# Attention with a distance penalty: two heads below each other in one output product, divided by row sums sent through DRAM

## The edit

ScalarE now copies only partitions 64 to 127 of the bank (`copy_upper`), and VectorE adds the other half to it (`fold`), writing 64 partitions of `y`: an even head its first 64, an odd head its last 64. One output product then serves two heads, against 128 rows of Wo. As the heads of a pair have different row sums, the division moves in front of the product: VectorE inverts the sums (`invert`, step 2 of the next head), the reciprocals go to DRAM in query order and come back spread over 64 partitions (`send_recip`), and VectorE multiplies `y` by them (`scale`, steps 6 and 7 of the even heads that follow). X then takes a plain sum of 128x512.

```diff
     for half, W in enumerate((I["L2_attn_Wq"], I["L2_attn_Wk"])):
-        cols = slice(half * AD, (half + 1) * AD)
-        sp.dma_start(G.wqk[k][:, cols], W[:, head]).then_inc(G.loaded[k], 16)
-        sp.dma_start(G.wo[k][cols, :], I["L2_attn_Wo"][head, :]).then_inc(G.loaded[k], 16)
+        sp.dma_start(G.wqk[k][:, half * AD:(half + 1) * AD], W[:, head]).then_inc(G.loaded[k], 16)
+
+
+def fetch_pair(sp, I, G, r):
+    k, at = r % PAIR_SLOTS, r % (AH // 2) * P
+    sp.dma_start(G.wo[k][:, :], I["L2_attn_Wo"][at:at + P, :]).then_inc(G.wo_loaded[k], 16)
...
-                for u in range(3, HEADS):
-                    wait(sp, o_added, (u - 3) * 2)
-                    fetch_head(sp, I, G, u)
+                def send_recip(u):
+                    rows = slice(u % 2 * AD, (u % 2 + 1) * AD)
+                    wait(sp, r_done, u + 1)
+                    sp.dma_start(recips[u].rearrange("(t p) -> p t", p=P), recip[u % 2][:, :],
+                                 allow_slow_non_contiguous=True).then_inc(r_sent, 16)
+                    wait(sp, r_sent, 16 * (u + 1))
+                    wait(sp, y_scaled, u // 2 * 2)
+                    sp.dma_start(along[rows, :], recips[u].partition_broadcast(AD)).then_inc(r_loaded, 16)
+
+                for u in range(HEADS):
+                    if u + 3 < HEADS:
+                        wait(sp, p_ready, u * 2)
+                        fetch_head(sp, I, G, u + 3)
+                    send_recip(u)
+                    if u % 2 == 0 and u + 4 < HEADS:
+                        wait(sp, o_added, u)
+                        fetch_pair(sp, I, G, u // 2 + 2)
...
-                def output(u, c):
-                    wait(pe, y_copied, u * 2 + c + 1)
-                    wait(pe, o_added, u * 2 + c)
-                    if c:
-                        wait(pe, low_done, min(HEADS, u + 3) * 2)
+                def output(r, c):
+                    wait(pe, wo_loaded[r % PAIR_SLOTS], 16 * (r // PAIR_SLOTS + 1))
+                    wait(pe, y_scaled, r * 2 + c + 1)
+                    wait(pe, o_added, r * 2 + c)
+                    if not c:
+                        wait(pe, low_done, min(HEADS, r * 2 + 4) * 2)
                     for t in range(TPC):
-                        mm = pe.matmul(p_x[:, t * P:(t + 1) * P], y[c][:, t * P:(t + 1) * P], wo[u % SLOTS][:, :],
+                        mm = pe.matmul(p_x[:, t * P:(t + 1) * P], y[c][:, t * P:(t + 1) * P], wo[r % PAIR_SLOTS][:, :],
                                        start=True, stop=True)
                     mm.then_inc(o_ready, 1)
...
-                        elif s == 1 and u:
-                            output(u - 1, 0)
+                        elif s == 1 and u > 2 and u % 2:
+                            output((u - 3) // 2, 1)
                         elif s == 2:
...
-                        elif s == 7 and u:
-                            output(u - 1, 1)
+                        elif s == 7 and u and u % 2 == 0:
+                            output(u // 2 - 1, 0)
+                output(HEADS // 2 - 1, 1)
...
-                def copy_result(u, c):
+                def copy_upper(u, c):
                     wait(act, pv_done, u * 4 + c * 2 + 2)
-                    wait(act, o_ready, (u - 1) * 2 + c + 1)
-                    act.copy(y[c][:, :], p_y[:, :]).then_inc(y_copied, 1)
+                    wait(act, y_copied, (u - 1) * 2 + c + 1)
+                    act.copy(upper[c][:, :], p_y[AD:P, :]).then_inc(upper_done, 1)
 
...
-                def add_output(u, c):
-                    if c == 0:
-                        wait(dve, x_done, (u + 1) * TPB)
-                        dve.reciprocal(recip[u % 2][:, :], sums[u % 2][:, :]).then_inc(r_done, 1)
-                        wait(dve, r_done, u + 1)
-                    wait(dve, o_ready, u * 2 + c + 1)
-                    wait(dve, o_added, u * 2 + c)
-                    for t in range(TPC):
-                        tile = u // AH * TPB + c * TPC + t
-                        ins = dve.scalar_tensor_tensor(out=X[:, tile, :], in0=p_x[:, t * P:(t + 1) * P],
-                                                       scalar=recip[u % 2][:, c * TPC + t:c * TPC + t + 1],
-                                                       in1=X[:, tile, :], op0=ALU.mult, op1=ALU.add)
-                    ins.then_inc(o_added, 1)
+                def fold(u, c):
+                    rows = slice(u % 2 * AD, (u % 2 + 1) * AD)
+                    wait(dve, upper_done, u * 2 + c + 1)
+                    wait(dve, o_ready, (u // 2 - 1) * 2 + c + 1)
+                    dve.tensor_tensor(y[c][rows, :], p_y[0:AD, :], upper[c][:, :], ALU.add).then_inc(y_copied, 1)
+
+                def invert(u):
+                    wait(dve, x_done, (u + 1) * TPB)
+                    wait(dve, r_sent, 16 * (u - 1))
+                    dve.reciprocal(recip[u % 2][:, :], sums[u % 2][:, :]).then_inc(r_done, 1)
+
+                def scale(r, c):
+                    wait(dve, r_loaded, 16 * 2 * (r + 1))
+                    wait(dve, y_copied, r * 4 + 3 + c)
+                    dve.tensor_tensor(y[c][:, :], y[c][:, :], along[:, c * CH:(c + 1) * CH], ALU.mult).then_inc(y_scaled, 1)
+
+                def add_output(r, c):
+                    first = r * 2 // AH * TPB + c * TPC
+                    wait(dve, o_ready, r * 2 + c + 1)
+                    wait(dve, o_added, r * 2 + c)
+                    dve.tensor_tensor(X[:, first:first + TPC, :], X[:, first:first + TPC, :],
+                                      p_x[:, :].rearrange("p (t d) -> p t d", d=D), ALU.add).then_inc(o_added, 1)
 
...
-                        if s == 1 and u:
-                            add_output(u - 1, 0)
+                        if s == (0 if u == HEADS else 2) and u:
+                            invert(u - 1)
+                        if s in (1, 5) and u:
+                            fold(u - 1, s // 4)
+                        if s == 1 and u > 2 and u % 2:
+                            add_output((u - 3) // 2, 1)
                         elif s == 4 and u + 1 < HEADS:
                             low_parts(u + 1, 0)
                         elif s == 6 and u + 1 < HEADS:
                             low_parts(u + 1, 1)
-                        elif s == 7 and u:
-                            add_output(u - 1, 1)
+                        if s >= 6 and u and u % 2 == 0:
+                            scale(u // 2 - 1, s - 6)
+                        if s == 7 and u and u % 2 == 0:
+                            add_output(u // 2 - 1, 0)
...
-                        elif u == HEADS and s == 2:
-                            wait(dve, o_added, HEADS * 2 - 1)
-                            norm.count_group(dve, 2)
-                wait(dve, o_added, HEADS * 2)
+                wait(dve, o_added, HEADS - 1)
+                norm.count_group(dve, 2)
+                add_output(HEADS // 2 - 1, 1)
+                wait(dve, o_added, HEADS)
```

More of the change, by code:

```diff
@@ L1902 @@
 SLOTS = 4
+PAIR_SLOTS = 3
 class HeadWeights:
@@ L1910, in __init__ @@
         self.wqk = [S.sb(f"wqk{k}", [P, 2 * AD]) for k in range(SLOTS)]
-        self.wo = [S.sb(f"wo{k}", [P, D]) for k in range(SLOTS)]
+        self.wo = [S.sb(f"wo{k}", [P, D]) for k in range(PAIR_SLOTS)]
         self.v_loaded = S.sem("v_loaded")
         self.loaded = [S.sem(f"loaded{k}") for k in range(SLOTS)]
+        self.wo_loaded = [S.sem(f"wo_loaded{k}") for k in range(PAIR_SLOTS)]
 def fetch_head(sp, I, G, u):
@@ L1928, in fetch_first_heads @@
         fetch_head(sp, I, G, u)
+    for r in range(2):
+        fetch_pair(sp, I, G, r)
 def alibi_attention_mixer(nc, C, I, G, X, xn, xnT):
@@ L1956, in alibi_heads @@
     with Stage(nc, "mix2_h") as S:
-        Wv, wqk, wo, v_loaded, loaded, dist = G.Wv, G.wqk, G.wo, G.v_loaded, G.loaded, C.dist
+        Wv, wqk, wo, v_loaded, loaded, wo_loaded, dist = G.Wv, G.wqk, G.wo, G.v_loaded, G.loaded, G.wo_loaded, C.dist
         V = [S.sb(f"V{k}", [P, HC, TPB, AD]) for k in range(2)]
@@ L1967, in alibi_heads @@
         turned = [S.sb(f"turned{c}", [P, TPB, CH]) for c in range(2)]
+        upper = [S.sb(f"upper{c}", [AD, CH]) for c in range(2)]
         y = [S.sb(f"y{c}", [P, CH]) for c in range(2)]
+        along = S.sb("along", [P, SEQ])
+        recips = nc.dram_tensor("mix2_recips", [HEADS, SEQ], F32, kind="Internal")
         p_s = [S.ps(f"p_s{k}", [P, SEQ]) for k in range(2)]
@@ L1979, in alibi_heads @@
         pv_done, y_copied, r_done = S.sem("pv_done"), S.sem("y_copied"), S.sem("r_done")
+        upper_done, y_scaled, r_sent, r_loaded = S.sem("upper_done"), S.sem("y_scaled"), S.sem("r_sent"), S.sem("r_loaded")
         o_ready, o_added = S.sem("o_ready"), S.sem("o_added")
@@ L1987, in value_bank, with added_before @@
             return p_x if n in EARLY or n >= TPB else p_y
+        def added_before(u):
+            return (u - 1) // 2 * 2
         with nc.Block() as block:
@@ L2029, in project @@
                     if c == 0:
```

(18 more changed lines are left out.)

## What the kernel has to compute

```python
def _L2_attn_ref(x, ln_gamma, ln_beta, Wq, Wk, Wv, Wo):
    ...
    xn = layer_norm(x, ln_gamma, ln_beta)
    ...
    att = jnp.einsum('bhid,bhjd->bhij', q, k) / DIM_HEAD ** 0.5
    att = att + alibi_bias(S, N_HEADS)[None]
    p = jax.nn.softmax(att, axis=-1)
    out = jnp.einsum('bhij,bhjd->bhid', p, v)
    out = out.transpose(0, 2, 1, 3).reshape(B, S, INNER)
    return out @ Wo
```

## Baseline

| what | value |
|---|---|
| time, median of 3 (lowest to highest) | 2338.32 us (2337.72 to 2340.63) |
| profiled execution: its own time, its span | 2338.98 us, 2337.2 us |
| busy over the span: TensorE, VectorE, ScalarE, GpSimd | 86%, 68%, 56%, 21% |
| bias tables of the heads (32), first and last begun | 1043.9 us, 1858.1 us |
| last output product of the stage begun | 1918.9 us |

### One profiled run, no edit

How to read it: one execution, slowest core, us unless ns; L and a number is a source line. 1 busy time by engine, 2 the same in 40 slices (tenths; PEclk the granted TensorE clock), 3 DMA queues, 4 the chain that set the end, 5 groups by cost and what they waited for, 6 DMA issues and landing times. The chain is left out here.

```text
span 2337.2 us, 38622 instructions
## 1 busy us (share of the span) xinstructions
PE 2010.1 (86%) x13837; PEld 1334.5 (57%) x13837; DVE 1582.2 (68%) x3143; ACT 1305.3 (56%) x2478; POOL 490.2 (21%) x555
## 2 busy tenths in 40 slices
PE   5766574899999983779999999999999987997999
PEld 3555461333333323656666666666666656987888
DVE  6796355888888833557777777777777766557545
ACT  5205242577777761456666666666666656443443
POOL 2001344111221213532222222222223202001000
PEclk8987686799999995879999999999999998998899
DMA  8000114011111001100000000000000004000000
GB/s 179 0 1 1 46 44 141 18 29 29 29 29 34 25 3 45 45 19 3 6 5 5 6 6 8 5 5 5 5 6 8 3 1 127 1 1 1 1 1 19
DMA packets 74089, 55.25 MB, mean 24 GB/s; under 512 B 24591, under 2 KB 65615, under 8 KB 73775
## 3 DMA queue, kind: packets, MB, share of 16 engines
q1 hardware_dynamic: 70542, 46.08, 7.5%
q0 software_dynamic: 2496, 5.13, 0.7%
q10 hardware_dynamic: 864, 1.57, 0.2%
HBM read 37.51 MB, written 13.93 MB: 22 GB/s over the span
## 5 line engine op out<-in xcount | busy, mean ns | idle before, releaser
L2233 DVE CUSTOM_DVE_ANT_0 mix_h_weights<-mix_h_p_s,mix_h_bias 128x1024 f32<-128x1024 f32 x256 | 313.2, 1224 | 223.1 <-PE mix_h_p_s L2065 172.2
L1739 ACT ACTIVATE mix_a_e<-mix_a_p_e 128x512 f32<-128x512 f32 (+3 forms) x768 | 328.2, 499 | 131.2 <-PE mix_a_p_e L1691 125.3
L2180 ACT ACTIVATE mix_h_weights<-mix_h_weights,mix_h_neg_max 128x1024 f32<-128x1024 f32 x256 | 294.8, 1152 | 93.2 <-DVE mix_h_neg_max L2233 93.0
L2065 PE MATMUL mix_h_p_s<-mix_h_k,mix_h_q 128*128 128x512 f32 x1024 | 332.9, 447 | 3.0 <-POOL mix_h_k L2009 3.0
L1767 DVE TENSOR_REDUCE mix_a_part_max<-mix_a_p_s 128x2 f32<-128x1024 f32 (+1 forms) x256 | 282.8, 1153 | 24.2 <-PE mix_a_p_s L1667 15.1
L2065 PEld LDWEIGHTS mix_h_p_s<-mix_h_k,mix_h_q 128*128 128x128 f32 x1024 | 180.8, 189 | 152.5 <-issue 128.2
L2076 PE MATMUL mix_h_p_t<-ident,mix_h_weights 128*128 128x128 f32 x2048 | 265.6, 273 | 0.3 <-DVE mix_h_turned L2242 0.3
L2076 PEld LDWEIGHTS mix_h_p_t<-ident,mix_h_weights 128*128 128x128 f32 x2048 | 239.0, 140 | 35.8 <-issue 0.8
L2093 PE MATMUL mix_h_p_y<-mix_h_turned,mix_h_V 128*64 128x512 f32 x1024 | 247.8, 605 | 0.0
L2172 ACT COPY mix_h_turned<-mix_h_p_t 128x512 f32<-128x512 f32 x256 | 149.8, 585 | 168.8 <-PE mix_h_p_t L2076 167.3
L1691 PE MATMUL mix_a_p_e<-mix_qs,mix_ks 50*128 50x512 bf16 (+3 forms) x768 | 186.2, 331 | 16.3 <-ACT mix_a_e L1739 10.6
(11 more groups left out here) (583 smaller groups left out, 3595.8 us busy)
## 6 DMA issues: line engine op xcount, KB each, us to landing
ffn_raw<-in_L_ffn_W_dram SPq DMA_DIRECT2D x8, 512.0 KB, 7.2
mix_qs<-mix_q SPq DMA_DIRECT2D x32, 96.0 KB
mix_ks<-mix_k SPq DMA_DIRECT2D x32, 96.0 KB
mix_qs<-mix_q SPq DMA_DIRECT2D x32, 64.0 KB
mix_ks<-mix_k SPq DMA_DIRECT2D x32, 64.0 KB
ffn_wo<-in_L_attn_Wo_dram SPq DMA_DIRECT2D x64, 32.0 KB, 1.9
ffn_wg<-in_L_ffn_Wg_dram SPq DMA_DIRECT2D x4, 512.0 KB, 8.7
ffn_wu<-in_L_ffn_Wu_dram SPq DMA_DIRECT2D x4, 512.0 KB, 8.1
```

Source lines behind the costliest of these rows:

```text
L1739: act.activation(e[:, (m * NG + n) % 3, j % 2 * 2 + j // 2, 0:w], p_e[at % 3][:, 0:w], ACT.Exp).then_inc(e_done, 1)
L2065: mm = pe.matmul(slot[:, keys], q1[u % 2][:, queries], k[u % 2][:, keys], start=(part == 0), stop=stop, skip_group_check=True)
L2180: act.activation(weights[g % 3][:, :], weights[g % 3][:, :], ACT.Exp, bias=neg_max[:, g % 4:g % 4 + 1], scale=-1.0, accum_out=sums[u % 2][ ...
L2233: dve.tensor_tensor_reduce(weights[g % 3][:, :], p_s[t % 2][:, :], bias[u % 2][:, at:at + SEQ], 1.0, 3.0e38, ALU.add, ALU.min, neg_max[:, ...
```

## A guess before measuring

TensorE was taken to bound the heads, with slack on VectorE: 2338.3 - 28.5 (output matmuls removed) + 2 (VectorE's load and fold) + 4 (end of the stage) = 2315.8 us; predicted 2316 us, range 2309 to 2330.

## Timing with the edit

About level: a run takes 0.46% more time than it did.

| what | before | after |
|---|---|---|
| time, median of 6 | 2338.51 us | 2349.14 us (2347.78 to 2353.12) |
| ratio, 95% interval | | 1.0046 [1.0033, 1.0059] |
| profiled execution: its time, its span | 2338.98, 2337.2 us | 2353.12, 2351.4 us |
| first bias table of the stage begun | 1043.9 us | 1051.3 us |
| first row extremum of the stage to its last (starts) | 854.8 us | 852.9 us |

The kernel became slower by 0.46%. The profiled execution of after was the slowest of its six and reached the stage 7.4 us late, in code that the change does not touch; so the stage is read from its own start. There the heads gained 1.9 us, where 26.5 were forecast, and the end of the stage lost 11.1, where 4 were forecast.

A forecast was written before the change was run, and what follows sets the result against it.

The forecast's parts named there:

- the end of the stage: Behind the last head: two more operations of 0.69, one product of 0.89, one sum of 0.69; 3 us, 4 with hand-offs.
- each of VectorE's new operations 0.69 us: In the heads: per pair, eight folds, scalings and sums of some 0.69 us replace four additions of 1.12; 4.5 us become 5.5.
- 2 us for their placement: In the heads: VectorE's extra load in steps 6 and 7 and the fold of step 1 cost 2 us over the stage.
- The trip through DRAM: Reciprocals, needed four steps or some 13 us after they are made, take some 9 us with hand-offs.
- The way to the other side that was named: Slow scattered store: round trip 18 us, VectorE waits some 3 us before each of 16 scalings, time near 2358; slower 0.09.
- The saving itself: TensorE in the heads: 32 of 64 groups of eight output matmuls removed at 0.89 us each, 28.5 us off.

## Afterwards

### Why the prediction was wrong

It forecast 2316 us, faster, and the kernel took 2349.1, 10.6 us more than before.

**The main cause: the second scaling collided with GpSimd.** The prediction gave each of VectorE's new operations 0.69 us and counted 2 us for their placement. One of them, the second multiplication of a pair by the reciprocals, starts 0.36 us after GpSimd begins the next bias table, since GpSimd is released by the last row extremum of the head and VectorE comes to the scaling one copy after it. It took 3.71 us in 14 pairs out of 16, with no wait recorded. Part of the 3 us reaches TensorE, through VectorE's copies of the turned weights: 1.4 us for each pair of heads (54.04 against 52.64 us without the collision). With GpSimd's table held back until the scalings were done, the stretch of the heads (from the first row extremum of the stage to its last) fell from 852.9 to 832.6 us and the kernel took 2328.9 us, faster than before; with both scalings moved ahead of the last scores instead, and GpSimd untouched, it fell to 833.1 us and 2329.0 us. So 20 us of the 33 between forecast and measurement are this collision, shown from both sides.

The Trainium skill has the rule on the page "SBUF — State Buffer", section "Who interferes with whom": a VectorE instruction with two inputs in SBUF contends with a GpSimd instruction that reads SBUF, and the later one waits. The trace agrees: 3.71 us beside the bias table against 0.69 without. By the same section of the Trainium skill an instruction of VectorE with at most one SBUF input, outside its two-port modes, does not contend. The trace agrees there too: the old division, which reads PSUM and SBUF, ran its usual 1.12 us for four from 1509.25 on, while GpSimd built a bias table from 1508.89.

**The sign was in the profile before.** A like collision, with another operation, stands in the trace of before: of eight applications of the norm within the heads, six took 0.33 to 0.35 us, and the two that met a bias table 1.33 and 4.02. Timeline of the kernel before:

```profile
1696.39 0.35 DVE L271 TENSOR_SCALAR xn<-X,mix_h_n_moments,mix_h_n_factor 128x128 f32<-128x128 f32 x1
...
1698.65 5.05 POOL L2001 TENSOR_SCALAR mix_h_bias<-dist 128x1920 f32<-128x1920 f32 x1 [3.69 <-DVE mix_h_neg_max L2233]
...
1699.75 4.02 DVE L271 TENSOR_SCALAR xn<-X,mix_h_n_moments,mix_h_n_factor 128x128 f32<-128x128 f32 x1
```

This operation has one tensor input in SBUF and was held all the same; whether it runs in a two-port mode, no run here shows. The prediction took 0.69 us for operations that read PSUM and carried it over to one that reads SBUF alone, while GpSimd was busy.

**The trip through DRAM: mis-sized, but harmless in the heads.** Estimated at 9 us, it took 9.8 for the store and 4.1 for the load, some 14 together. The room was 14.75 us in the middle, where 13 were estimated, so it was nearly used up, and VectorE waited twice, under 0.5 us each. The way to the other side that was named, a store so slow that VectorE stands 3 us before each of 16 scalings, did not happen (added to the prediction's own sum these waits give 2364 us, not the 2358 it named): the kernel came out slower for a reason that was not on the list.

**The end of the stage: right in kind, short in size.** Forecast 4 us longer, from the last row extremum to the next layer's first matmul, it was 11.1 longer. The wait of the last scaling for the reciprocals is 5.9 of them: with the last head's trip through DRAM left out, and with it that head's own division, the end fell from 33.2 to 27.3 us. The prediction counted the new operations there but asked only for the heads whether the trip fits. The traces place the remaining 5.2 us. They arise ahead of the last statistics of X, which begin 13.0 us after the last row extremum before and 18.2 in the kernel without the trip; from there both take 9.1 to 9.2 us to the next layer. In order, the last product with V begins 0.75 us later, as it waits for the fold of the half before it. Another 1.5 are the last fold and scaling in front of the output product. The last 3.0 are a second output product, which cannot begin until the sum ahead of it has been taken, and matmuls at a lower clock: eight output matmuls took 1.66 and 2.05 us there, the second eight at a granted clock of 0.50, that is 1.2 GHz, against 1.16 for the last eight before at 1.00. What the clock alone costs there was not tried.

**The saving itself: right, and a little large.** Of 64 groups of eight output matmuls 32 go away; at 0.89 us each they were to give 28.5 us, 26.5 after 2 us for placement. Without the collision the heads' stretch is 22.2 us under before, and a pair in the middle fell from 54.13 to 52.64 us, 0.75 us for each group removed. The windows of before and of the kernel with GpSimd's table held back, each over its own heads' stretch, show where the other 4.3 us went:

```profile
1052.62:1907.44 854.82, 853.65 (x4724) 556.14 (x4723) 626.35 (x1194) 574.89 (x978) 196.08 (x99) 1.00 0.02 5
...
1052.32:1884.90 832.58, 828.45 (x4476) 528.70 (x4475) 640.17 (x1071) 573.28 (x978) 196.19 (x99) 1.00 0.08 14
```

TensorE has 248 matmuls less there, that is 31 groups and not 32, and 25.2 us less of busy time, 0.81 us for a group. The 0.89 us was the distance of two weight loads; the matmuls of a group, in the timeline of before, hold TensorE from 1508.03 to 1508.85:

```profile
1508.03 1.06 PE L2104 MATMUL mix_h_p_x<-ffn_wo,mix_h_y 128*128 128x128 f32 x8
...
1508.85 1.17 PE L2065 MATMUL mix_h_p_s<-mix_h_k,mix_h_q 128*128 128x512 f32 x4
```

That is 3.3 us of the 4.3; TensorE's idle time rose by 3.0 us, from 1.2 to 4.1, where 2 were counted for placement, which is the other 1.0. That TensorE bounds the heads holds: it was busy 828.45 of 832.58 us there once the collision was gone.

Together: 20.3 us of collision, 7.1 of the end beyond the 4 forecast and 4.3 of a smaller saving make 31.7 of the 33.3 us.

### What to carry to other kernels

When a new VectorE operation has all its operands in SBUF, look for what GpSimd does at the moment it will start, above all where both are released by the same instruction; one wait for GpSimd, or the operation one step earlier, turned this change from 0.46% slower into 0.5% faster. Such a loss is not among the waits of a profile: look at the spread of durations within one group of instructions, and at groups whose mean is far above their median. A round trip that is hidden in a loop has to be asked after once more for the last turn, where nothing is left to hide it.

### What the runs showed of the hardware that was not expected

The two kinds of collision end at different points of GpSimd's instruction. The multiplication with two SBUF inputs ended 4.07 us after the start of the 5.05 us table, so it was done about a microsecond before the table's reported end, and let go earlier than that. (The ends that the profile gives for GpSimd are rough, but both kinds are measured against the end of the same instruction.) The one-input application of the norm ran to that end: in the timeline of before shown above, to 1703.77 beside a table that ended at 1703.70, and in the timeline of after likewise:

```profile
1704.63 5.05 POOL L2032 TENSOR_SCALAR mix_h_bias<-dist 128x1920 f32<-128x1920 f32 x1 [3.68 <-DVE mix_h_neg_max L2266]
1704.70 5.05 DVE L271 TENSOR_SCALAR xn<-X,mix_h_n_moments,mix_h_n_factor 128x128 f32<-128x128 f32 x1
```

Why they differ was not tried. A store of 1,024 single numbers from SBUF to DRAM landed in 9.8 us, nearly three times the 3.4 us of a load of as many.
